# Scaling a combined weight by sums of squares, with the input loaded first

### What is the reference?

```python
x = x + attention(layernorm(x))      # q = h Wq^T + bq, k = h Wk^T + bk, v = h Wv^T + bv
                                     # softmax(causal(q k^T) / 16) v, one head of width 256
x = x + cross(layernorm(x))          # h1 = h ctx^T; gelu(h1) * h1; times ctx (64 rows)
x = x + ffn(layernorm(x))            # Hadamard, 4 bit quantisation by row, ternary weights
```

### What was edited?

The power of two for M now comes from the sums of squares of Wk, Wq and bq, which ScalarE takes as each weight lands (a square with accumulation) and three groups of small matmuls sum over the partitions. Their exponents are halved and added in integer arithmetic on VectorE. The input is loaded before wk and wq, and wvT waits for the second half of the input alone. TensorE's opening runs 15 and then 4 matmuls on zeros, and M's two halves stand between the groups of transposes. ScalarE makes the high part of M's second half. The value product takes the tiles in pairs, high parts of both before the low parts. Constant scales are adapted to this.

```diff
@@ -27,15 +29,15 @@
 N_CORES = 8
 P = 128
 LN_EPS = 1e-5
-X_SCALE = 2.0 ** 3
+X_SCALE = 1.0
 W_SCALE = 2.0 ** 13
-M_SCALE = 2.0 ** 7
-V_SCALE = 2.0 ** -6
+M_SCALE = 2.0 ** 10
+V_SCALE = 2.0 ** -3
 P_SCALE = 2.0 ** 14
-G_MIN = 2.0 ** -35
-V_DOWN = 2.0 ** -8
-NORM_MIN = 2.0 ** -100
+NORM_DOWN = 2.0 ** -8
+NORM_MIN = 2.0 ** -107
 EXPONENT = 0x7F800000
+FIELD = 2.0 ** 23
 LOW_HALF = 0x4340
 ROUND = 1.5 * 2.0 ** 23 + LOW_HALF
 LEVEL = 192.0
...
@@ -58,6 +60,11 @@
     V_KEPT = V_SCALE * W_SCALE * X_SCALE
     S_EXP = SM_SCALE / (Q_KEPT * X_SCALE)
 
+    HALVED = 63 - 8
+    M_FIELD = (127 + math.log2(M_SCALE) + 2 * HALVED) * FIELD
+    EXP_FIELD = (127 + math.log2(S_EXP) - 2 * HALVED) * FIELD
+    V_FIELD = (127 + math.log2(W_SCALE) + HALVED) * FIELD
+
     ROOT_C = float(C) ** 0.5
     XN_UP = X_SCALE * ROOT_C
 
...
@@ -90,7 +97,7 @@
 
         W_BANK, WF_BANK = bank(0, 3), bank(1, 3)
         M_PART = [bank(1, 1 + kc)[:, 0:C] for kc in range(KC)]
-        TOTAL = [bank(0, 2)[:, 0:1], bank(1, 0)[:, 0:1]]
+        NORM_K, NORM_Q, NORM_V = bank(0, 2)[:, 0:1], bank(1, 0)[:, 0:1], bank(1, 3)[:, 0:1]
 
 
         wq_sb = sb("wq_sb", [P, KC, C], F32)
...
@@ -260,12 +266,10 @@
                 tiles = slice(h * NH, (h + 1) * NH)
                 sp.dma_start(xb[b][:, tiles], x[b][:, tiles]).then_inc(ld_x[b][h], 16)
 
+            x_half(0, 0)
+            x_half(0, 1)
             sp.dma_start(wk_sb[:], wk).then_inc(ld_wk, 16)
             sp.dma_start(wq_sb[:], wq).then_inc(ld_wq, 16)
-            x_half(0, 0)
-            x_half(0, 1)
-            sp.wait_ge(ld_wq, 16)
-            sp.wait_ge(ld_x[0][0], 16)
             sp.wait_ge(ld_x[0][1], 16)
             sp.dma_start(wvT_sb[:], wvT).then_inc(ld_wv, 16)
             x_half(1, 0)
...
@@ -388,11 +393,32 @@
                     nc.scalar.activation(xn0[b][:, i, :], xb[b][:, i, :], ACT.Identity, bias=shift0[b][:, i:i + 1],
                                          scale=rstd0[b][:, i:i + 1]).then_inc(xn0_ready[b][i], 1)
 
+            def norm(squares, weights, total, ready):
+
+                nc.scalar.activation(squares[:], weights, ACT.Square, scale=NORM_DOWN, accum_out=total[:, 0:1])\
+                    .then_inc(ready, 1)
+
+            def bias_norm():
+                act.wait_ge(ld_early, 16)
+                norm(bq_sq, bq_sb, sq_b, bq_norm)
+
+            def key_weights_norm():
+                act.wait_ge(ld_wk, 16)
+                norm(wk_sq, wk_sb[:], sq_k, wk_norm)
+
+            def query_weights_norm():
+                act.wait_ge(ld_wq, 16)
+                norm(wq_sq, wq_sb[:], sq_q, wq_norm)
+
             def value_weights_norm():
-
                 act.wait_ge(ld_wv, 16)
-                nc.scalar.activation(wv_sq[:], wvT_sb[:], ACT.Square, scale=V_DOWN, accum_out=sqv[:, 0:1])\
-                    .then_inc(wv_norm, 1)
+                norm(wv_sq, wvT_sb[:], sq_v, wv_norm)
+
+            def m_high(kc):
+
+                act.wait_ge(m_scale_ready, 1)
+                act.wait_ge(m_psum, kc + 1)
+                nc.scalar.activation(m_hi[:, kc, :], M_PART[kc], ACT.Copy, scale=wsc[0][:, 0:1]).then_inc(m_hi_ready[kc], 1)
 
             def value_weights_hi():
                 act.wait_ge(wv_scale_ready, 1)
...
@@ -478,8 +504,12 @@
 
             act.dma_start(early_sb[:], early).then_inc(ld_early, 16)
             normalise_input(0, (0, 1), 1)
+            bias_norm()
+            key_weights_norm()
+            query_weights_norm()
+            input_hi(0)
+            m_high(1)
             value_weights_norm()
-            input_hi(0)
             value_weights_hi()
             query_hi(0)
             weights_abs()
...
@@ -603,51 +633,47 @@
                 dve.wait_ge(x3_ready, u + 1)
                 unit_stats(2, u, x3).then_inc(stats_ready[2], 1)
 
-            def rows_of_m(kc):
-
+            def key_scale():
+
+                dve.wait_ge(wk_total, 1)
+                link(nc.vector.tensor_scalar(pw_k[:], NORM_K.bitcast(I32), 1, EXPONENT, ALU.logical_shift_right,
+                                             ALU.bitwise_and))
+                nc.vector.tensor_scalar(down_k[:], pw_k[:], -1.0, M_FIELD, ALU.mult, ALU.add)
+                nc.vector.tensor_scalar(up_k[:], pw_k[:], EXP_FIELD, None, ALU.add)
+
+            def m_scales():
+
+
+                dve.wait_ge(wq_total, 1)
+                link(nc.vector.tensor_scalar(pw_q[:], NORM_Q.bitcast(I32), 1, EXPONENT, ALU.logical_shift_right,
+                                             ALU.bitwise_and))
+                nc.vector.tensor_tensor(wsc[0][:].bitcast(I32), down_k[:], pw_q[:], ALU.subtract).then_inc(m_scale_ready, 1)
+                dve.wait_ge(m_scale_ready, 1)
+
+            def m_high(kc):
                 dve.wait_ge(m_psum, kc + 1)
-                nc.vector.tensor_reduce(redm[:, kc:kc + 1], M_PART[kc], AX.X, ALU.max,
-                                        apply_absolute_value=True).then_inc(m_absmax, 1)
-
-            def largest_bias():
-
+                nc.vector.tensor_scalar(m_hi[:, kc, :], M_PART[kc], wsc[0][:, 0:1], None, ALU.mult).then_inc(m_hi_ready[kc], 1)
+
+            def biases():
                 dve.wait_ge(w_psum, 1)
-                link(nc.vector.tensor_reduce(redw[:], W_BANK[:, 0:KC], AX.X, ALU.max, apply_absolute_value=True))
-                nc.vector.tensor_scalar(redw_min[:], redw[:], G_MIN, None, ALU.max).then_inc(w_absmax, 1)
-
-            def m_scales():
-
-                dve.wait_ge(m_total, 1)
-                link(nc.vector.tensor_scalar(pw[0][:].bitcast(I32), TOTAL[0].bitcast(I32), EXPONENT, None,
-                                             ALU.bitwise_and))
-
-                link(nc.vector.tensor_scalar(wsc[0][:].bitcast(I32), pw[0][:].bitcast(I32), -1.0,
-                                             (254.0 + 7.0) * 2.0 ** 23, ALU.mult, ALU.add))
-
-            def m_high():
-                for kc in range(KC):
-                    nc.vector.tensor_scalar(m_hi[:, kc, :], M_PART[kc], wsc[0][:, 0:1], None, ALU.mult)\
-                        .then_inc(m_hi_ready, 1)
                 nc.vector.tensor_scalar(q_bias[:], W_BANK[:, 0:KC], wsc[0][:, 0:1], X_SCALE, ALU.mult, ALU.mult)\
                     .then_inc(q_bias_ready, 1)
-                nc.vector.tensor_scalar(exp_scale[:], pw[0][:], S_EXP, None, ALU.mult)
-
-            def m_low():
-                for kc in range(KC):
-                    dve.wait_ge(m_hi_ready, kc + 1)
-                    nc.vector.scalar_tensor_tensor(m_lo[:, kc, :], M_PART[kc], wsc[0][:, 0:1], m_hi[:, kc, :],
-                                                   ALU.mult, ALU.subtract).then_inc(m_ready, 1)
+                nc.vector.tensor_tensor(exp_scale[:].bitcast(I32), up_k[:], pw_q[:], ALU.add)
+
+            def m_low(kc):
+                dve.wait_ge(m_hi_ready[kc], 1)
+                nc.vector.scalar_tensor_tensor(m_lo[:, kc, :], M_PART[kc], wsc[0][:, 0:1], m_hi[:, kc, :],
+                                               ALU.mult, ALU.subtract).then_inc(m_ready, 1)
 
             def wv_scales():
 
                 dve.wait_ge(wv_total, 1)
-                link(nc.vector.tensor_scalar(norm_v[:], TOTAL[1], NORM_MIN, None, ALU.max))
-                link(nc.vector.tensor_scalar(pw[1][:].bitcast(I32), norm_v[:].bitcast(I32), 1, EXPONENT,
-                                             ALU.logical_shift_right, ALU.bitwise_and))
-
-                nc.vector.tensor_scalar(wsc[1][:].bitcast(I32), pw[1][:].bitcast(I32), -1.0, 195.0 * 2.0 ** 23,
-                                        ALU.mult, ALU.add).then_inc(wv_scale_ready, 1)
-                nc.vector.tensor_scalar(v_scale[:], pw[1][:], 2.0 ** 72 / (P_SCALE * V_KEPT), None, ALU.mult)
+                link(nc.vector.tensor_scalar(pw_v[:], NORM_V.bitcast(I32), 1, EXPONENT, ALU.logical_shift_right,
+                                             ALU.bitwise_and))
+
+                nc.vector.tensor_scalar(wsc[1][:].bitcast(I32), pw_v[:], -1.0, V_FIELD, ALU.mult, ALU.add)\
+                    .then_inc(wv_scale_ready, 1)
+                nc.vector.tensor_scalar(v_scale[:], pw_v[:].bitcast(F32), 2.0 ** 72 / (P_SCALE * V_KEPT), None, ALU.mult)
 
             def ternary_steps():
 
...
@@ -777,17 +803,16 @@
             zero_context()
             input_var(0, 0, slice(0, NH))
             input_var(0, 1, slice(NH, NT))
-            rows_of_m(0)
             input_shift(0, slice(0, NH), 1)
-            rows_of_m(1)
-            normalise_input(0, (2,), 2)
-            largest_bias()
-            normalise_input(0, (3,), 2)
+            normalise_input(0, (2, 3), 2)
+            key_scale()
             m_scales()
-            m_high()
-            m_low()
+            m_high(0)
+            m_low(0)
+            biases()
+            m_low(1)
+            input_lo(0)
             wv_scales()
-            input_lo(0)
             input_stats(1, 0)
             input_var(1, 1, slice(0, NT))
             query_lo(0)
...
@@ -877,29 +902,30 @@
```

(95 more changed lines are left out.)

### What did one profiled run look like?

How to read it: one execution, slowest core, us unless ns; L and a number is a source line. 1 busy time by engine, 2 the same in 40 slices (tenths; PEclk the granted TensorE clock), 3 DMA queues, 4 the chain that set the end, 5 groups by cost and what they waited for, 6 DMA issues and landing times.

```text
span 72.7 us, 1199 instructions; the slowest of 8 cores (71.5 to 72.7 us)
## 1 busy us (share of the span) xinstructions
PE 59.6 (82%) x395; PEld 42.9 (59%) x395; DVE 57.9 (80%) x162; ACT 40.8 (56%) x87; POOL 27.1 (37%) x36
## 2 busy tenths in 40 slices
PE   3979596999999979999999999989999946271410
PEld 1328492336885735898599898779976724250200
DVE  4005979957759995996997999989999999999970
ACT  3300375718399298255598994853285924855500
POOL 2001600199300000029300309939729292388500
PEclk9999995556999999999999999999999999999955
DMA  0985597920000000000000000000000002100343
GB/s 0 201 267 145 125 251 165 314 82 0 9 0 0 0 0 0 5 0 5 0 9 0 0 0 0 0 0 0 0 0 0 9 0 94 51 0 0 144 159 129
DMA packets 2389, 3.93 MB, mean 54 GB/s; under 512 B 272, under 2 KB 656, under 8 KB 2384
## 3 DMA queue, kind: packets, MB, share of 16 engines
q1 hardware_dynamic: 2240, 3.80, 18.3%
q10 hardware_dynamic: 144, 0.07, 0.4%
HBM read 2.82 MB, written 1.05 MB: 53 GB/s over the span
## 4 chain that ended last, share of the span: by engine, by line
PE 40%; DVE 37%; DMA 7%; ACT 5%; issue 5%; SPq 2%
PE bank L862 35%; DMA x<-in_x 7%; DVE st L545 4%; DVE amax L752 4%; DVE x L726 3%; DVE sums L735 2%; DVE ytmp L766 2%; DVE gated_h L720 2%; DVE yout L773 2%; DVE qs L754 2%; PE bank L986 2%; DVE rstd_q L750 2%; ACT L450 2%; PE bank L916 2%; DVE st L594 1%
## 5 line engine op out<-in xcount | busy, mean ns | idle before, releaser
L304 POOL TENSOR_TENSOR rstd<-var,mhalf 128x2 f32<-128x2 f32 (+1 forms) x10 | 6.5, 657 | 25.4 <-DVE var L593 21.0
L545 DVE BATCH_NORM_STATS2 st<-x 128x6 f32<-128x512 f32 x10 | 6.9, 696 | 4.4 <-DMA x<-in_x 4.4
L388 ACT ACTIVATE xn<-x,shift,rstd 128x256 f32<-128x256 f32 x6 | 3.2, 589 | 5.9 <-DVE shift L573 5.9
L425 ACT ACTIVATE prob<-bank,ebias,exp_scale 128x128 f32<-128x128 f32 (+3 forms) x8 | 4.9, 622 | 1.7 <-DVE ebias L691 1.5
L463 ACT ACTIVATE rounded<-bank,rnd,qinv 128x256 f32<-128x256 f32 x8 | 4.2, 566 | 2.5 <-DVE qinv L759 2.5
L862 PE MATMUL bank<-v_hi,pT_hi 128*128 128x256 f16 x20 | 5.5, 272 | 0.0
L862 PE MATMUL bank<-v_lo,pT_hi 128*128 128x256 f16 x20 | 5.5, 272 | 0.0
L862 PE MATMUL bank<-v_hi,pT_lo 128*128 128x256 f16 x20 | 5.5, 272 | 0.0
L862 PE MATMUL bank<-late_sb,uT 128*128 128x128 f32 x32 | 4.7, 284 | 0.9 <-ACT uT L455 0.9
L862 PEld LDWEIGHTS bank<-late_sb,uT 128*128 128x128 f32 x32 | 4.0, 191 | 1.8 <-issue 1.8
L320 POOL TENSOR_TENSOR sums<-x 128x256 f32<-128x256 f32 x6 | 4.3, 731 | 1.9 <-DVE x L726 1.9
(11 more groups left out here) (122 smaller groups left out, 173.5 us busy)
## 6 DMA issues: line engine op xcount, KB each, us to landing
x<-in_x SPq DMA_DIRECT2D x4, 256.0 KB, 4.6
out_y<-yout SPq DMA_DIRECT2D x3, 256.0 KB, 2.1
wk_sb<-in_wk SPq DMA_DIRECT2D x1, 256.0 KB, 3.8
wq_sb<-in_wq SPq DMA_DIRECT2D x1, 256.0 KB, 4.2
wvT_sb<-in_wvT SPq DMA_DIRECT2D x1, 256.0 KB, 2.5
late_sb<-in_late SPq DMA_DIRECT2D x1, 256.0 KB, 6.1
wfT_sb<-in_wffnT SPq DMA_DIRECT2D x1, 256.0 KB, 6.7
cT_sb<-in_ctxT SPq DMA_DIRECT2D x1, 256.0 KB, 6.9
```

Of the source, the lines that this page charges most:

```text
L304: nc.gpsimd.tensor_tensor(rstd[k][u][:], var[k][u][:], mhalf[:, 0:UNITS[u][2]], ALU.pow)\
L388: nc.scalar.activation(xn0[b][:, i, :], xb[b][:, i, :], ACT.Identity, bias=shift0[b][:, i:i + 1], scale=rstd0[b][:, i:i + 1]).then_inc(xn0 ...
L425: nc.scalar.activation(prob[b][:, i, 0:w], score_bank(b, i)[:, 0:w], ACT.Exp, bias=ebias[b][:, i:i + 1], scale=exp_scale[:, 0:1], accum_ou ...
L545: return nc.vector.bn_stats(dst.rearrange("p i s -> p (i s)"), src[:, first:first + 2, :].rearrange("p i c -> p c i"))
```

### What were the times without the change?

| What | us |
|---|---|
| time, median of 2 runs | 75.51 (75.4 to 75.62) |
| the profiled execution: its own time | 74.81 |
| the profiled execution: span of its slowest core (3) | 72.7 |
| spans of cores 0 to 7 | 71.7, 71.5, 71.5, 72.7, 71.8, 72.0, 71.5, 72.2 |
| mean granted TensorE clock of cores 0 to 7 | 0.927, 0.927, 0.956, 0.926, 0.938, 0.914, 0.956, 0.915 |
| busy on core 3: PE, DVE, ACT, POOL | 59.6, 57.9, 40.8, 27.1 |
| second half of batch 0's input in use, core 3 | 7.06 |
| first transpose, core 3 | 9.14 |
| first query product, core 3 and core 2 | 11.59 and 12.30 |
| first score product, core 3 and core 2 | 20.60 and 19.26 |

### What was expected?

Up to batch 0's scores TensorE's fixed order was taken to set the pace; 1.2 us later query start plus 0.5 later value scale minus 1.2 from the clock gave about 0.5 us slower, 76.0 us, range 74.3 to 77.4.

### Faster or slower?

Slower: a run takes 2.1% more time than it did.

The changed kernel takes 76.48 us (median of 11 executions) against 75.48 us for the kernel before, run beside it. The ratio is 1.021, with a 95% interval of 1.015 to 1.027, so it is slower by about 1.6 us. The profiled execution took 75.92 us.

What follows compares the result with a forecast made beforehand.

Steps and rivals of the forecast that it cites:

- The start of the query product: TensorE's first query product, queued behind 5.25 us of list and 0.25 on VectorE: at 13.5 us, 1.2 later than core 2.
- the first transposes at 7.1 us: Start of TensorE's list: loading the input first brings the first transposes some 2 us forward, to about 7.1 us.
- The later value scale: Value weights' scale, read behind the input's low part: some 0.5 us more before the scores.
- The clock: TensorE's opening: busier work should keep the full clock on all cores and give the slowest about 1.2 us.
- The strongest way to the other side: Small matmuls overlap better, query starts no later than core 2, every core keeps its clock: 73.9 us; faster by over 2%: 0.16.
- The sum, 1.2 + 0.5 - 1.2: Whole kernel: later query start plus later value scale minus clock gain, about 0.5 us slower.
- first term: Query product's later start on TensorE, counted as 1.2 us of loss.
- middle term: Value weights' scale read later, before the scores, counted as 0.5 us of loss.
- third term: Full clock kept on the slowest core by a busier opening, counted as 1.2 us of gain.

### Why was the prediction right, and where it was wrong?

The forecast of 76.0 us, with slower the likelier side within 2%, had the direction; the measured 76.48 us lies in its range, and the ratio of 1.021 lies just beyond the 2%.

**The main cause.** The kernel is slower than before because the scale of the value weights was moved behind the query's high products and the input's low part. TensorE then waits 0.40 us for the high part of Wv and 0.72 us for its low part, in a stretch where it has no slack. With that scale put back to its early place, and nothing else, the kernel took 74.67 us, a ratio of 0.997 (0.991 to 1.003) in place of 1.021: the 1.8 us are more than the whole loss. Putting the value product back from pairs of tiles to one tile after the other left the kernel at 76.65 us and made TensorE's wait for the low part longer (1.16 us), so the pairs are not the cause.

The query product's later start (1.2 us) costs too, and with the scale early it is made good by gains elsewhere. With 11 matmuls on zeros in place of 15 and 4, two cores kept the clock; their query product started at 12.36 and 12.76 us in place of 13.20, and they ended after 72.8 and 73.2 us in place of 73.7. No time of the whole kernel shows this alone, since six other cores lost the clock there.

**The start of the query product** was put at 13.5 us, by counting TensorE's list from the first transposes to the bias product. It was 13.20 us (median of eight cores; 12.03 before). The items came out as counted: on core 5 0.86 us for the four matmuls on zeros, 1.31 for the key norm and M's first half (counted 1.35), 0.44 for four transposes (0.55), 2.34 for the query norm, M's second half and the bias (2.45), and 0.29 through VectorE. The sum of this step came out, 0.3 us too high. That M's products stand behind the input is borne out: with the weights loaded first again, and the rest of the change kept, three cores with the full clock began their query product at 14.90 to 15.28 us, although the load of wq was no longer the last. Where the list begins was in part luck. The prediction put the first transposes at 7.1 us by the arrival of the input; they stood at 7.17 us (median), but on five cores of eight it was the end of the 15 matmuls on zeros that let them start. With 11 of them, the two cores that kept the clock began their transposes at 6.45 and 6.85 us. The four matmuls between the transposes and the key norm are not 0.86 us of pure cost either: left out, with the value scale early, they brought the query product only 0.4 us forward in the one profiled execution, because the key norm then waits for ScalarE's square of wk. The kernel before did M's and the bias's 2.9 us of products while it waited for the input; the change fills that time with zeros and does them afterwards.

**The later value scale** was put at 0.5 us. This is the term that was mis-sized: it is worth 1.8 us. The prediction named the lateness and did not follow the chain behind it: on core 5 0.19 us from the start of the scale to the high part, 1.3 for the high and the scaled copy on ScalarE, 1.16 for the low part on GpSimd. With the steps between, this ran from 15.63 to 18.39 us. TensorE's query product ended at 16.28, and behind it the value product's eight matmuls with the high part (0.9 us) were all it had to put in between. It also left out that the norm's own small matmuls (0.36 us) now stand between the query products.

**The clock** was to give the slowest core about 1.2 us back. The step was right in direction: in the profiled execution after, no core is below the full clock between 7 and 50 us, while before four of eight were (core 3 at 0.50 from 12 to 16 us), and core 3 took 9.01 us from query to scores against 6.69 to 6.96 on full-clock cores. That the busier opening is what keeps it is borne out by the kernel with 11 matmuls on zeros, where six of eight cores lost the clock. What it is worth to the time is not measured by itself. But with the value scale early again the query product still starts over a microsecond later than before (13.45 us, median of its profiled execution, against 12.03), and the kernel is level with the one before: from query to scores it takes 6.1 us on every core, against 6.7 to 9.0.

**A gain that the prediction left out.** Even against the full-clock cores before, 6.1 us from query to scores are 0.6 to 0.85 us less. There TensorE still waited inside this stretch, on core 2 for the input's low part, for one:

```profile
14.85 0.82 PE L862 MATMUL bank<-xT_lo,m_hi 128*128 128x512 f16 x3 [0.21 <-DVE xT_lo L667]
```

With the scale early TensorE has no such wait. Which part of the new order removes it was not tried.

**The strongest way to the other side** asked for a query start as early as on core 2 before (12.30 us) and for the clock on every core. The clock came, the early start did not. The sum, 1.2 + 0.5 - 1.2, has a first term that was measured at 1.2 and a middle term that is 1.8. Its third term was not measured alone, and the gain above is missing from it. So that 0.5 us of forecast stand so close to a measured 1.0 us (medians) or 1.6 us (ratio) is in part luck: the middle term made the forecast too fast, and the missing gain made it too slow.

That the new way of taking M's scale is by itself better or worse than the old one was not tried.

### What carries over to other kernels?

Where an engine works through a fixed list without slack, price a move by where the moved result's whole chain ends, not by the first instruction that comes later: here a scale that VectorE makes, one number per partition, had two copies on ScalarE and a subtraction on GpSimd behind it. Work that needs only early loads belongs in the time before the last load lands, and small sums belong in a wait that exists anyway; the value norm's matmuls cost 0.36 us between the query products and nothing in the 0.3 us wait for q_bias. Filler matmuls that look like waste in the chain can be what holds the clock, so take them out one group at a time and look at every core, not at the median.

### What was not expected of the hardware?

Fewer matmuls on zeros cost far more than they save. With 11 in place of 15 + 4 the kernel went from 76.48 to 82.16 us, since six cores of its profiled execution fell to mean clocks of 0.85 to 0.89, and core 0 ran 13 us at 0.51. With 15 and no 4, and the value scale early, three executions of four had one or two such cores, 79.0 to 81.6 us against 73.95; with both groups in place and the scale early it was one of ten.

The opening itself can run at the low rate for longer than it seems. On core 5 after, the 15 opening matmuls take 6.1 us, 0.41 us each on average, where the next four start 0.22 us apart (0.86 us in the chain), though the granted clock of the windows reads 1.00 for both (first window: the 15; second: what follows):

```profile
1.20:7.30 6.10, 6.10 (x15) 2.17 (x16) 3.08 (x8) 2.71 (x6) 1.42 (x2) 1.00 0.87 208
7.30:12.00 4.70, 4.70 (x33) 4.03 (x31) 1.17 (x6) 2.13 (x6) 0.00 (x0) 1.00 0.96 276
```

A spacing almost twice as long fits the lower of the two levels (1.2 and 2.4 GHz), though the granted clock reads as the higher one. So at the very start the spacing of like matmuls is the better sign of the two.
